# Self step cut into two halves eight groups apart, and look-ups selected by three instructions for ten columns

## The diff under test

VectorE's self step ends after the variance; the rest of it (reciprocal, scaling, sum) becomes `own_rest`, called eight groups later, before the next step's first half. ScalarE's root moves from four groups ahead of VectorE's step to two groups behind it in group numbers, and the store of the finished nodes moves by three groups. In `ask`, one instruction takes both five-column groups where two did. In `place`, ten fused compare, multiply and accumulate instructions of 50 columns each become a compare, a multiply in place in PSUM and a reduction, each over all ten columns of the group.

```diff
--- before.py
+++ after.py
@@ -572,7 +572,7 @@
         FILLED = 16 * ((TILES - COLS) // FILL_A)
         TAIL = SGROUPS
         PREP_AT, BIAS_AT, OWN_AT, OWN_GAP, FOLD_AT = 26, 30, 40, 8, 154
-        assert OWN_AT + OWN_GAP * (NSTEPS - 1) < FOLD_AT - 2
+        assert OWN_AT + OWN_GAP * NSTEPS < FOLD_AT
 
 
         LIST_AT, CMP_AT = 50, 74
@@ -976,11 +976,11 @@
                     full = N // P
                     act.dma_start(x_all[:, 0:full, :], x[0:full * P, :].rearrange("(b p) f -> p b f", p=P)).then_inc(own.x, 16)
                     act.dma_start(x_all[0:N - full * P, full, :], x[full * P:N, :]).then_inc(own.x, 16)
-                i, at = divmod(s + 4 - OWN_AT, OWN_GAP)
+                i, at = divmod(s - 2 - OWN_AT, OWN_GAP)
                 if at == 0 and 0 <= i < NSTEPS:
                     act.wait_ge(own.var, i + 1)
                     act.activation(self_mom[6], self_mom[5], ACT.Sqrt).then_inc(own.std, 1)
-                if s == FOLD_AT:
+                if s == FOLD_AT + 3:
                     act.wait_ge(own.done, NSTEPS)
                     act.dma_start(pre_tab.rearrange("(b p) f -> p b f", p=P), x_all).then_inc(own.stored, 16)
             act.wait_ge(order.scat[0], ATTR_TOTAL)
@@ -1657,18 +1657,13 @@
                 dve.wait_ge(o.row_in[q % 4], q // 4 * 16 + 16)
                 wait(dve, o.asked, q)
                 n = min(SG, COLS - q * SG)
-                for g in range(-(-n // CG)):
-                    k, first = q % 2 * 2 + g, first_a[0:NB, :, q * (SG // CG) + g]
-                    ch.post(dve.tensor_scalar(quarter[0:NB, g, :], first, small[0:NB, 4:5], 0.25, ALU.add, ALU.mult))
+                at, groups = q % 2 * 2, -(-n // CG)
+                first = first_a[0:NB, :, q * (SG // CG):q * (SG // CG) + groups].rearrange("p k g -> p g k")
+                ch.post(dve.tensor_scalar(quarter[0:NB, 0:groups, :], first, small[0:NB, 4:5], 0.25, ALU.add, ALU.mult))
                 dve.tensor_scalar(asked[:, q % 2, 0:n * P].rearrange("p (j e) -> p j e", e=P), row_bc[:, q % 4, 0:n, P:2 * P], iota_p[:, 0:1], None, ALU.is_equal)
                 ch.sync()
-                for g in range(-(-n // CG)):
-                    ch.post(dve.tensor_copy(split_a[0:NB, q % 2 * 2 + g, 0:SPANS], quarter[0:NB, g, :]))
-                ch.sync()
-                for g in range(-(-n // CG)):
-                    at = split_a[0:NB, q % 2 * 2 + g, :]
-                    ins = dve.tensor_tensor(at[:, SPANS:LOOK], quarter[0:NB, g, :], at[:, 0:SPANS], ALU.subtract)
-                ins.then_inc(o.asked, 1)
+                ch(dve.tensor_copy(split_a[0:NB, at:at + groups, 0:SPANS], quarter[0:NB, 0:groups, :]))
+                dve.tensor_tensor(split_a[0:NB, at:at + groups, SPANS:LOOK], quarter[0:NB, 0:groups, :], split_a[0:NB, at:at + groups, 0:SPANS], ALU.subtract).then_inc(o.asked, 1)
 
             def place(q):
 
@@ -1680,11 +1675,11 @@
                     dve.scalar_tensor_tensor(out=unread(q, j).rearrange("p (j e) -> p j e", e=P), in0=row_bc[:, q % 4, j - jj:j + 1, 0:P], scalar=cell_f[:, c:c + 1],
                                              in1=earlier[:, (CG - 1 - jj) * P:CG * P].rearrange("p (j e) -> p j e", e=P),
                                              op0=ALU.is_equal, op1=ALU.mult, accum_out=later[:, q % 2, j:j + 1])
-                for j in range(n):
-                    c = q * SG + j
-                    ins = dve.scalar_tensor_tensor(out=junk_x[:, P + j * LOOK:P + (j + 1) * LOOK], in0=iota_k[:, :], scalar=span_f[:, c:c + 1], in1=look_bank(q)[:, j * LOOK:(j + 1) * LOOK],
-                                                   op0=ALU.is_equal, op1=ALU.mult, accum_out=found[:, q % 2, j:j + 1])
-                ch(ins)
+                own_span = junk_x[:, P:P + n * LOOK].rearrange("p (j k) -> p j k", k=LOOK)
+                look = look_bank(q)[:, 0:n * LOOK].rearrange("p (j k) -> p j k", k=LOOK)
+                ch(dve.tensor_tensor(own_span, iota_k[:, :].unsqueeze(1).to_broadcast([P, n, LOOK]), span_f[:, q * SG:q * SG + n].unsqueeze(2).to_broadcast([P, n, LOOK]), ALU.is_equal))
+                ch(dve.tensor_tensor(look, look, own_span, ALU.mult))
+                ch(dve.tensor_reduce(found[:, q % 2, 0:n], look, mybir.AxisListType.X, ALU.add))
                 if q >= POS:
                     dve.wait_ge(order.scat[q % 2], ((q - POS) // 2 + 1) * (16 * SG))
                 dve.scalar_tensor_tensor(out=pos_a[:, q % POS, 0:n], in0=found[:, q % 2, 0:n], scalar=4.0, in1=later[:, q % 2, 0:n], op0=ALU.mult, op1=ALU.add).then_inc(o.placed, 1)
@@ -1766,6 +1761,9 @@
                     ins = dve.bn_stats(self_stats[:, j, :], self_hid[:, j])
                 c(ins)
                 mean_var(c, self_stats, self_mom, 1e-9).then_inc(own.var, 1)
+
+            def own_rest(s):
+                c = ch
                 dve.wait_ge(own.std, s + 1)
                 c(dve.reciprocal(self_mom[7], self_mom[6]))
                 for j in range(BSTEP):
@@ -1796,6 +1794,8 @@
                 if q == BIAS_AT:
                     bias_block()
                 i, at = divmod(q - OWN_AT, OWN_GAP)
+                if at == 0 and 0 <= i - 1 < NSTEPS:
+                    own_rest(i - 1)
                 if at == 0 and 0 <= i < NSTEPS:
                     own_step(i)
                 if q == FOLD_AT:
```

## The computation

```python
def _branch(x, W, b, scale, offset, idx):
    h = jax.nn.relu(x @ W.T + b)
    mean = jnp.mean(h, axis=1, keepdims=True)
    var = jnp.var(h, axis=1, keepdims=True) + EPS
    s = scale[idx * d:(idx + 1) * d]
    o = offset[idx * d:(idx + 1) * d]
    return (h - mean) * s * jax.lax.rsqrt(var) + o
...
feat_neigh = jax.ops.segment_sum(edge_val[:, None] * feat_in[edge_col], edge_row, num_segments=n)
feat_self_trans = _branch(feat_in, W_self, b_self, scale, offset, 0)
feat_neigh_trans = _branch(feat_neigh, W_neigh, b_neigh, scale, offset, 1)
return feat_self_trans + feat_neigh_trans
```

## Where the time went without the edit

| what | before |
|---|---|
| time, median of 3 runs | 14722.26 us |
| the profiled execution: time / span | 14712.75 us / 14710.4 us |
| granted TensorE clock, mean | 0.698 |
| busy over the span: VectorE / GpSimd / TensorE / ScalarE | 9381.1 / 6935.1 / 7608.1 / 4392.7 us |
| scatters of the sort (L867), whole span | 1660, 1687.6 us busy, 1017 ns each, 1284.4 us idle before them |
| one VectorE group with GpSimd idle, from one L1690 to the next (1551.02 to 1559.74 us) | 8.72 us |
| share of the final chain put on VectorE | 3% |

### Profiler output for the unedited kernel

How to read it: one execution, slowest core, us unless ns; L and a number is a source line. 1 busy time by engine, 2 the same in 40 slices (tenths; PEclk the granted TensorE clock), 3 DMA queues, 4 the chain that set the end, 5 groups by cost and what they waited for, 6 DMA issues and landing times. The chain is left out here.

```text
span 14710.4 us, 237609 instructions
## 1 busy us (share of the span) xinstructions
PE 7608.1 (52%) x49340; PEld 5796.8 (39%) x49341; DVE 9381.1 (64%) x37882; ACT 4392.7 (30%) x12927; POOL 6935.1 (47%) x7131
## 2 busy tenths in 40 slices
PE   4000000013433334899989998777887764443443
PEld 4000000013333333544454444677777763333333
DVE  6655455544444444999989999566666665555556
ACT  1000000000000001788868887455555540000001
POOL 3655545566666664000000000566666656666665
PEclk5555555555555555899989999899999985555555
DMA  4433333383211112333323333344444433322332
GB/s 111 150 104 107 104 99 107 106 115 53 46 46 46 46 46 59 87 98 98 99 68 98 98 98 83 108 108 107 107 107 107 107 91 69 69 69 69 69 69 70
DMA packets 1501998, 1286.19 MB, mean 87 GB/s; under 512 B 419163, under 2 KB 1364862, under 8 KB 1501214
## 3 DMA queue, kind: packets, MB, share of 16 engines
q1 hardware_dynamic: 1044628, 690.15, 19.4%
q0 software_dynamic: 224352, 469.74, 12.1%
q10 hardware_dynamic: 232626, 122.48, 3.2%
HBM read 1121.05 MB, written 160.62 MB: 87 GB/s over the span
## 5 line engine op out<-in xcount | busy, mean ns | idle before, releaser
L900 POOL DMA_INDIRECT work<-q_tab,pay_a x1760 | 1769.9, 1006 | 2609.0 <-DMA q_tab<-work 1693.3
L1441 PE MATMUL ps<-work 128*96 128x512 bf16 x9024 | 2628.9, 383 | 0.0
L1822 DVE TENSOR_TENSOR big<-big,ps 128x128 f32 (+1 forms) x5280 | 1498.0, 284 | 1414.7 <-issue 972.5
L867 POOL DMA_INDIRECT edges_a<-work,big x1660 | 1687.6, 1017 | 1284.4 <-DMA work<-in_edge_attr_dram 675.1
L2091 DVE TENSOR_SCALAR work<-work 128x512 bf16<-128x512 f16 x7896 | 2268.1, 349 | 3.6 <-PE ps L1441 3.4
L900 POOL DMA_INDIRECT work<-h_tab,pay_a x1760 | 1672.9, 951 | 894.0 <-issue 487.6
L900 POOL DMA_INDIRECT work<-in_x_dram,pay_a x1760 | 1682.3, 956 | 837.9 <-issue 507.8
L1437 PE MATMUL ps<-big,work 128*128 x9024 | 1876.9, 208 | 274.8 <-issue 164.0
L1311 PE MATMUL ps<-work 128*128 128x128 f32 x3520 | 907.4, 435 | 1540.6 <-DVE work L1814 637.3
L1591 PE MATMUL ps<-work 128*128 128x129 f32 x3520 | 915.6, 441 | 1093.5 <-DVE work L1814 534.3
L2041 DVE TENSOR_SCALAR work<-work,iota_p 128x512 f32<-128x512 bf16 (+1 forms) x880 | 378.7, 430 | 1684.9 <-remote 1614.3
(11 more groups left out here) (378 smaller groups left out, 15509.6 us busy)
## 6 DMA issues: line engine op xcount, KB each, us to landing
work<-pair_lo SPq DMA_DIRECT2D x2256, 128.0 KB
work<-edges_a SPq DMA_DIRECT2D x440, 256.0 KB
work<-lo_rows SPq DMA_DIRECT2D x880, 128.0 KB
pay_a<-key_rows SPq DMA_DIRECT2D x166, 640.0 KB
work<-in_edge_attr_dram ACTq DMA_DIRECT2D x166, 640.0 KB
work<-in_x_dram,pay_a POOLq DMA_INDIRECT x1760
work<-q_tab,pay_a POOLq DMA_INDIRECT x1760
work<-h_tab,pay_a POOLq DMA_INDIRECT x1760
```

Of the source, the lines that this page charges most:

```text
L867: pool.indirect_dma_start(out=edges_a, out_offset=bass.IndirectOffsetOnAxis(ap=pos_a[:, s % POS, j:j + 1], axis=0), in_=stage_a[:, k, j, : ...
L900: pool.indirect_dma_start(out=ring[:, at:at + width], out_offset=None, in_=table, in_offset=bass.IndirectOffsetOnAxis(ap=pay[:, e, 1:2], a ...
L1441: m = pe.matmul(ps[0:H3, 4 + kk // QUADS_G, :], lhsT=pair_msg[:, kk % 4, j * H3:(j + 1) * H3], rhs=pair_hot[:, kk % 4, j, :], start=kk % Q ...
L1822: dve.tensor_tensor(o, o, tile_sums, ALU.add).then_inc(p.acc, 1)
```

## On the chip

Change in run time: -3.8%.

The kernel after took 14155.18 us (median; 14145.64 to 14172.25), the kernel before 14716.07 us beside it. The ratio is 0.9619, 95% interval 0.9609 to 0.963: 561 us less. The profiled execution went from 14712.75 to 14137.93 us.

What follows compares the result with a forecast made beforehand. The prediction took the sort to be bound by GpSimd's waits for late loads, with VectorE hardly ahead. Savings of 530 us in the 14 periods and 100 us in other groups, about 630 us, gave 14100 us, range 13970 to 14320.

Steps and rivals of the forecast that it cites:

- the 690 us: In the sort, GpSimd's idle time behind ScalarE's waiting root, 14 x 49 us, at most this much leaves GpSimd's path.
- the gain of the look-ups: In the sort, some 48 VectorE instructions a group become 28; fewer gaps take VectorE from 15.0 to 12.4 us a group.
- The 116 us: In the sort, eight groups with a self step were to take this instead of 154 us, saving 530 us over 14.
- GpSimd's own time: In the sort, GpSimd's own pace was put at about 13 us a group, above VectorE's new 12.4 us.
- the other groups: In the sort, the 52 groups outside the 14 periods were to gain about 1.9 us each, 100 us.
- less favourable case: In the sort, gaps come from traffic, not count: VectorE needs 140 us for eight groups, only 200 us won, 14520 us.
- slower case: In the sort, three dependent wide instructions cost VectorE 0.4 us more a group, the wait returns elsewhere: 14790 us; slower 0.02.

## Looking back

### Why the prediction was right, and where its sum was off

The prediction said 14100 us, range 13970 to 14320; the kernel took 14155 us, 561 us less than before (0.9619) where 616 to 622 us were forecast.

**The main cause.** ScalarE had the root of the self step in its program four groups ahead of the point where VectorE makes the variance, between two attribute loads. VectorE was not four groups ahead: when ScalarE came to a root, VectorE had placed no group beyond ScalarE's own at any of the 14. So ScalarE stood still for 67 us in each step, the next loads were requested late, and GpSimd waited 675 us for them over the sort. After the change it waited 19 us for loads. With only the self step cut in two and its root moved, the kernel took 14287 us, 414 us less than before, and the wait for loads was 20 us.

**The share of VectorE.** The prediction said that not all of the 690 us stays away, because VectorE hardly keeps ahead, and that fewer instructions make it faster. Both were shown. With only the self step cut and its root moved, the waits for positions rose from 73 to 311 us, and VectorE was never more than one group ahead of the scatters in the 14 periods; with the look-ups changed too they are 110 us. With only the look-ups and `ask` changed and the root at its old place, the kernel took 14315 us, 386 us less, because at 8 of 14 roots VectorE was four groups ahead and ScalarE didn't wait. The halves overlap: 414 and 386 us alone, 561 us together.

**Count, not work.** The prediction took the gain of the look-ups to lie in gaps, which go with the number of instructions, and not in work. Shown: the three wide instructions take 2.04 us a group (2.0 was forecast), no less than the 1.9 us of the ten pairs without gaps. With 18 one-element instructions a group added to the kernel after (1.17 us of work), it took 14271 us; with two more 500-column compares instead (1.42 us of work) 14121 us. That is 150 us for 16 more instructions a group, 56 ns each. So VectorE's time goes with the number of its instructions more than with their work, though at less than half of the price by count that was put on it before these runs (130 ns each).

**The period.** 154 us were to become 116 us; 154.2 became 115.2 us. The 14 periods (groups 36 to 147) took 2144 us before and 1616 us after, 528 us less where 530 us were forecast. The size was right, partly by luck. The 116 us were VectorE's time: eight groups of 12.4 us (8.7 us of work and 0.58 of the gaps that it had before) and 17 us of self step. The gaps were taken from the 15.0 us a group of the stretch before the self steps. With only the self step cut and its root moved, where VectorE sets the pace with all its instructions, a period took 122.8 us, which leaves 13.2 us a group beside the same 17 us. With the gaps of 13.2 us instead, the same sum gives VectorE some 108 us for a period after, an estimate. So its price was too high. GpSimd's own time was put too low, at about 13 us a group or 104 us a period; it is 108 us: 80 scatters of 1.049 us, each with 0.30 us before it. The other 7 us are waits for VectorE's positions, 98 us over the 14 periods; the sum had no term for gaps that come in stretches, as they do below.

**The step that was mis-sized: the other groups, and GpSimd's own pace.** The prediction gave the groups outside the 14 periods 1.9 us each (it counted 52; there are 54), 100 us, because GpSimd's own pace was put at about 13 us a group. They gained 43 us, 0.8 us each. Here are the starts of scatters by group, from the timelines (us from the span's start):

| stretch | before | after | gain |
|---|---|---|---|
| groups 0 to 19 | 231.2 to 523.4 | 234.5 to 515.4 | 11 |
| groups 20 to 35 | to 764.3 | to 743.6 | 13 |
| groups 36 to 147, the 14 periods | to 2908.3 | to 2359.8 | 528 |
| groups 148 to 165 | to 3177.8 | to 2610.5 | 19 |

One part is shown: a scatter now takes 1049 ns where it took 1017, which with the 0.30 us before each makes 13.5 us a group, and gives 54 us back over the sort, some 18 us of it in these 54 groups if it is spread evenly. Nor do the 15.0 us a group hold for all of them: the first twenty took 14.6 us each before. After, the groups outside the periods took 13.9 to 14.3 us each.

**A figure that the runs refute.** The prediction's less favourable case said that if the gaps didn't go with the count, VectorE would need 140 us for a period, 14520 us. With only the self step cut and its root moved, where VectorE has every instruction of before, the period was 122.8 us. The 15.0 us a group of the stretch before the self steps was too dear a price for VectorE within the periods. The prediction's slower case, wide instructions that cost VectorE 0.4 us more a group, found nothing in the runs: with two more compares, 1.42 us a group, the kernel took 14121 us.

What VectorE's gaps are was not settled. They come in stretches. This is the kernel before, busy time by stretch (us from the span's start, length, TensorE busy, its weight loads, VectorE, ScalarE, GpSimd, each with instructions, then granted clock, DMA share, GB/s):

```profile
1577.00:1607.00 30.00, 1.79 (x30) 1.40 (x30) 29.65 (x137) 1.26 (x9) 20.20 (x18) 0.50 0.50 148
1607.00:1697.00 90.00, 1.30 (x23) 1.04 (x24) 25.28 (x125) 2.10 (x15) 60.97 (x62) 0.50 0.33 99
1697.00:1727.00 30.00, 6.61 (x53) 5.68 (x52) 26.02 (x139) 0.00 (x0) 0.00 (x0) 0.51 0.23 86
```

And the kernel after:

```profile
1587.00:1657.00 70.00, 5.75 (x77) 4.54 (x77) 66.31 (x223) 1.89 (x14) 54.98 (x50) 0.50 0.52 160
1657.00:1737.00 80.00, 5.41 (x46) 4.70 (x46) 27.67 (x83) 2.93 (x22) 61.40 (x62) 0.52 0.40 118
```

VectorE runs at full speed for 30 or 70 us, beside a busy GpSimd and more DMA traffic than later, and then at a quarter or a third of it for 80 or 90 us. So neither GpSimd's work nor the traffic of the moment explains it alone. In a slow stretch of the kernel before most instructions start 0.70 or 1.40 us apart, whether they are long or short:

```profile
1536.34 0.27 DVE L1685 SCALAR_TENSOR_TENSOR big<-big,ps 128x50 bf16<-128x50 f32 x1 [1.30 <-issue]
1537.74 0.08 DVE L1685 DVE_READ_ACCUMULATOR big<-big,ps 128x1 f32 x1 [1.14 <-issue]
1538.44 0.27 DVE L1685 SCALAR_TENSOR_TENSOR big<-big,ps 128x50 bf16<-128x50 f32 x1 [0.61 <-issue]
```

That fits a shortage of instructions: the sort is straight-line code. The profile's instruction queue moved 317 packets, 2.59 MB, before and 275, 2.25 MB, after; 298 with the 18 tiny and 277 with the two wide ones. These packets follow the count only roughly: with only the look-ups changed, VectorE has as many instructions as after, and the queue moved 290 packets. The Trainium skill, "Runtime: NRT & Kernel Launch", section "Instruction fetch mechanics", says that an engine's sequencer fetches its instructions through a DMA queue of its own in blocks of 256, while it executes the block before, and that the cost of crossing to the next block is mostly hidden. That the count costs time, 150 us for 16 instructions a group, would fit a fetch that isn't hidden. That the gaps are this fetch is argued and not shown, since no run changed the fetch and nothing else. And the count isn't the whole of it. From 240 to 510 us VectorE has the same program in the kernel after and in the one with only the look-ups changed, yet it was busy for 231.6 us in the one and for 265.1 us in the other, beside the same 0.53 DMA share.

### What to carry to other kernels

An instruction that waits for another engine, placed in the program that also requests loads, holds up every load behind it; put it after the point where its input is surely ready, and split the consumer so that the answer has time to come. When two edits both look like a cure for one wait, time each alone: their gains need not add. In long straight-line code beside heavy DMA traffic count instructions before you count columns: here two wide instructions were free where eighteen tiny ones with less work were not.

### What the runs showed of the hardware that was not expected

A GpSimd scatter's duration goes with what VectorE runs beside it: 1017 and 1023 ns on average with the old look-ups, 1049 to 1054 ns with the new ones, 1077 ns with two more compares. Single scatters of the kernel after beside VectorE, from its timeline:

```profile
1204.47 0.95 POOL L867 DMA_INDIRECT edges_a<-work,big  x1 [0.30 <-issue]
...
1204.48 0.75 DVE L1675 SCALAR_TENSOR_TENSOR big<-pay_a,big 128x512 bf16<-128x512 f16 x1
...
1208.37 0.55 DVE L1663 TENSOR_SCALAR big<-pay_a,iota_p 128x1280 bf16<-128x1280 f16 x1
1208.44 1.30 POOL L867 DMA_INDIRECT edges_a<-work,big  x1 [0.30 <-issue]
```

The undisturbed duration is 0.96 us. The first of these took 0.95 us beside a two-input instruction, the second 1.30 us. In the kernel after, the scatters whose first 0.95 us met no VectorE instruction took 957 ns on average (401 of them), those that met the 1280-column compare of `ask` (L1663) 1223 ns (158), those that met the new compare of two inputs (L1680) 1071 ns (204). One scatter meets several instructions, so these means overlap. The two more compares, which read two inputs from on-chip memory, moved the mean of all scatters by 28 ns. The Trainium skill, "SBUF — State Buffer", section "SBUF: two separate sides", says that VectorE instructions in a two-port mode, or with two such inputs where the GpSimd instruction reads that memory too, can hold the port pair that GpSimd shares. The direction of the measured means agrees with it; which instruction delayed which scatter wasn't isolated.
